# Order inside the stages of a macaron block (FFN, mamba, FFN) on one core: gate and up against down, norms, decays, final product

### Which function is being tuned?

```python
def ffn(x, gate, up, down):                 # I = 1792, each weight dequantized first
    return (silu(x @ gate.T) * (x @ up.T)) @ down.T

def mamba(x):                               # D = 1024, N = 16, K = 4, R = 32
    u, gate = split(x @ W_in.T)
    u = silu(causal_depthwise_conv(u, conv_w, K) + conv_b)
    dt, B, C = split(u @ Wx.T)              # each RMS-normed with its weight
    delta = softplus(dt @ Wdt.T + dt_bias)
    state_t = exp(delta_t * A) * state_{t-1} + (delta_t * u_t) * B_t     # D x N, over 512 steps
    y_t = sum_n state_t * C_t + u_t * D_param
    return (y * silu(gate)) @ W_out.T

x = x + 0.5 * ffn(layernorm(x))
x = x + mamba(layernorm(x))
x = x + 0.5 * ffn(layernorm(x))
```

### What does the change do?

Five orders are changed; no instruction is added or taken out, and PLAN stays as it is.

1. PE, FFN stages behind a mamba stage: gate and up of tile 2 (`gate_up(1, 0)`) are issued in front of `down(0, 0)`, the first that writes the accumulators. Other FFN stages keep their order.
2. POOL: a layer norm's power and shift are issued between the weighing and the additions of a duo, no longer behind both; a norm that isn't prepared a stage ahead gets this place in the last duo of the stage before.
3. ACT, mamba stages: the first duo's decays stand around the copies of the transposed rows and no longer around the first convolution input.
4. ACT, mamba stages: the scaled rows of the next stage are made behind the last `conv_out`, no longer in front of the one before it.
5. DVE, output stages: `gate` and `final` of a tile stand in front of all four scans of its duo, no longer behind the first two.

```diff
 # POOL
-            def duos(n):
-                for _ in range(n):
+            def duos(n, norm=None):
+                for i in range(n):
                     weigh_up_to(summed[0] + 3)
+                    if norm and i == n - 1:
+                        norm_rstd(norm)
                     add_up()
+                if norm and not n:
+                    norm_rstd(norm)
...
             def ffn(layer, c, nxt):
-                if stage not in PREPARED:
+                if stage == STAGES[0]:
                     norm_rstd(stage)
...
+                late = behind(stage) if behind(stage) not in PREPARED else None
                 for n in range(IT):
-                    duos(tiles[n])
-                    if n == 0 and nxt:
-                        norm_rstd(nxt)
+                    duos(tiles[n], {0: nxt, IT - 1: late}.get(n))
...
             def mamba(c, nxt):
-                if ("m", c) not in PREPARED:
-                    norm_rstd(("m", c))
                 duos(before)
                 for j in range(DT):
-                    duos(tiles[j])
-                    if j == NORM_AT:
-                        norm_rstd(nxt)
+                    duos(tiles[j], nxt if j == NORM_AT else None)
...
             def out(c, nxt):
-                if ("g", c) not in PREPARED:
-                    norm_rstd(("g", c))
+                late = behind(("g", c)) if behind(("g", c)) not in PREPARED else None
                 duos(before)
                 for n in range(DT):
-                    duos(tiles[n])
-                    if n == 0 and nxt:
-                        norm_rstd(nxt)
+                    duos(tiles[n], {0: nxt, DT - 1: late}.get(n))
 # ACT
             def mamba(c, nxt):
-                duos(min(before, 1))
+                duos(before)
                 if ("m", c) not in PREPARED:
                     normed(("m", c))
-                duos(max(before - 1, 0))
+                if tiles[0]:
+                    decay(0)
                 transposed(("m", c))
+                if tiles[0]:
+                    decay(1)
...
                     for j in range(DT + 1):
-                        if j < DT and tiles[j]:
+                        if 0 < j < DT and tiles[j]:
                             decay(0)
                         if j < DT:
                             conv_in(j)
-                        if j < DT and tiles[j]:
+                        if 0 < j < DT and tiles[j]:
                             decay(1)
-                        if j == NORM_AT + 2:
-                            normed(nxt)
                         if j:
                             conv_out(j - 1)
                         if j < DT and tiles[j]:
                             duos(tiles[j] - 1)
+                        if j == DT:
+                            normed(nxt)
 # DVE, output stages
                 for n in range(DT):
-                    parts(min(DUO * tiles[n], 2))
                     gate(n // 2, n % 2)
                     final(n // 2, n % 2)
-                    parts(max(DUO * tiles[n] - 2, 0))
+                    duos(tiles[n])
 # PE, FFN stages but the first
-                    down(0, 0, None)
-                    for it in range(1, last):
+                    if (layer, c) not in TAIL:
+                        down(0, 0, None)
+                    gate_up(1, 0, None)
+                    if (layer, c) in TAIL:
+                        down(0, 0, None)
+                    down(0, 1, None)
+                    gate_up(1, 1, None)
+                    down(1, 0, None)
+                    for it in range(2, last):
```

More of the change, by code:

```diff
@@ L445, in ffn @@
                 before, tiles = PLAN[stage]
-                if stage not in PREPARED:
+                if stage == STAGES[0]:
                     norm_rstd(stage)
-                if stage == STAGES[0]:
                     up_low(0, 0)
```

### Where does the old version spend its time?

One profiled execution on the slowest core, in us unless ns is written; L12 is line 12 of the kernel. 1 busy time (PEld: TensorE's weight loads), 2 busy tenths in 40 slices (PEclk: granted clock), 3 DMA queues, 4 the chain that ended last, 5 costly groups with the idle time before them and its releaser, 6 DMA issues. The chain is left out here.

```text
span 1008.4 us, 12715 instructions
## 1 busy us (share of the span) xinstructions
PE 828.9 (82%) x4296; PEld 574.3 (57%) x4296; DVE 723.4 (72%) x1298; ACT 424.5 (42%) x1018; POOL 675.5 (67%) x450
## 2 busy tenths in 40 slices
PE   3897779959699778859976799686899768999798
PEld 2665656637566445746644466475566446666565
DVE  5862629968569989777989699785499987962222
ACT  5421654336564435564443344364544434421100
POOL 3220029978679999958999699795599996940000
PEclk9998889969799989978999899777799888999799
DMA  9984220105110225410114201032101240004000
GB/s 310 330 277 170 82 85 1 43 11 167 34 39 4 61 80 163 115 44 1 42 69 130 69 26 43 26 88 55 59 26 43 84 147 1 1 7 141 1 1 21
DMA packets 45378, 78.02 MB, mean 77 GB/s; under 512 B 4449, under 2 KB 19041, under 8 KB 45313
## 3 DMA queue, kind: packets, MB, share of 16 engines
q1 hardware_dynamic: 40704, 60.43, 19.6%
q10 hardware_dynamic: 4608, 16.78, 4.9%
HBM read 72.87 MB, written 4.33 MB: 77 GB/s over the span
## 5 line engine op out<-in xcount | busy, mean ns | idle before, releaser
L404 POOL TENSOR_TENSOR scanbuf<-u,scanbuf 128x1024 f32<-128x1024 f32 x128 | 301.6, 2357 | 67.2 <-DVE st L837 46.4
L561 ACT ACTIVATE dA<-delta,a_sb 128x256 f32<-128x256 f32 x512 | 222.1, 469 | 228.7 <-DVE st L837 225.4
L1126 PE MATMUL acc<-wd,hT_f 128*128 128x512 f32 x448 | 222.3, 624 | 26.2 <-issue 13.1
L1112 PE MATMUL gu<-xT_f,wg 128*128 128x256 f16 x1344 | 179.8, 288 | 34.3 <-DVE xT_f L814 21.2
L1112 PEld LDWEIGHTS gu<-xT_f,wg 128*128 128x128 f16 x1344 | 137.2, 103 | 112.7 <-issue 69.1
L837 DVE TENSOR_TENSOR_SCAN st<-dA,carry,scanbuf 128x256 f32<-128x256 f32 x256 | 177.2, 742 | 28.4 <-POOL scanbuf L404 14.0
L837 DVE TENSOR_TENSOR_SCAN st<-dA,scanbuf 128x256 f32<-128x256 f32 x256 | 161.2, 682 | 48.7 <-ACT dA L561 25.5
L415 POOL TENSOR_TENSOR scanbuf<-scanbuf 128x512 f32<-128x512 f32 x128 | 162.5, 1270 | 18.5 <-DVE scanbuf L850 18.5
L1112 PE MATMUL gu<-xT_f,wu 128*128 128x256 f16 x1344 | 172.7, 280 | 0.0
L422 POOL TENSOR_TENSOR y<-y,scanbuf 128x512 f32<-128x512 f32 x128 | 162.3, 1268 | 10.9
L850 DVE TENSOR_TENSOR scanbuf<-st,scanbuf 128x1024 f32<-128x1024 f32 x128 | 156.7, 1224 | 5.1
(11 more groups left out here) (83 smaller groups left out, 665.9 us busy)
## 6 DMA issues: line engine op xcount, KB each, us to landing
stream<-in_wstream SPq DMA_DIRECT2D x96, 256.0 KB, 2.7
scanbuf<-bc_scratch ACTq DMA_DIRECT2D x32, 512.0 KB, 4.8
stream<-diag_scratch SPq DMA_DIRECT2D x24, 256.0 KB, 2.6
scanbuf<-in_gate_q SPq DMA_DIRECT2D x6, 512.0 KB, 5.6
scanbuf<-in_gate_s SPq DMA_DIRECT2D x6, 512.0 KB, 6.7
scanbuf<-in_up_q SPq DMA_DIRECT2D x6, 512.0 KB, 7.2
scanbuf<-in_up_s SPq DMA_DIRECT2D x6, 512.0 KB, 8.2
y<-in_down_q SPq DMA_DIRECT2D x12, 256.0 KB, 4.1
```

The costliest lines, as they stand in the source:

```text
L404: nc.gpsimd.tensor_tensor(wbuf[:, 2 * h:2 * h + 2, :, :], u2[:, c % 2, 2 * jj:2 * jj + 2, :].unsqueeze(2).to_broadcast([P, 2, QN, T]), bcr ...
L561: ins = nc.scalar.activation(dA[s][:, i, :], delta2[:, c % 2, 2 * jj + s, :], ACT.Exp, scale=a_sb[:, p, 2 * jj + s, QN * h + i:QN * h + i ...
L1112: ins = nc.tensor.matmul(gu[s][:, which, :], w[:, a, k, bass.ds(it * 256 + s * P, P)], xT16[:, b, k, :], start=(k == 0 and a == b), stop=( ...
L1126: ins = nc.tensor.matmul(acc[tt][:, :], hT[:, s, tt * P:(tt + 1) * P], tile(wd, it * 2 + s), start=starts, stop=ends)
```

### How fast was the old version?

| | |
|---|---|
| median of three runs | 1009.65 us (1006.08 to 1012.43) |
| the profiled execution | 1010.13 us, span 1008.4 us |
| PE busy | 828.9 us (82%) |
| DVE busy | 723.4 us (72%) |
| POOL busy | 675.5 us (67%) |
| ACT busy | 424.5 us (42%) |
| mean granted TensorE clock | 0.912 |

### What did the forecast say?

No one engine was the limit; hand-overs between stages cost, with PE, DVE and POOL 77 to 91% busy. Terms of 14, 5, 5, 8 and 1 summed to 33 us, halved to 16 off 1009.65: 994 us, range 982 to 1006.

### Faster or slower?

Run time went down by 2.9%.

The kernel after took 980.15 us (median of four runs, 979.2 to 985.21) against 1009.36 us before (also four runs, one more than the 1009.65 us above rests on): ratio 0.9711, 95% interval 0.9687 to 0.9734, 29.2 us less. The profiled execution took 979.29 us.

A forecast was written before the change was run, and what follows sets the result against it.

The forecast's parts named there:

- the halving: Whole kernel: of 33 us summed gains half, 16 us, was kept for overlap and for relieved engines running into POOL's pace.
- POOL's 4.9 us a duo: POOL's work for each duo, 2.36 + 1.27 + 1.27 us, which an engine relieved at a hand-over was said to soon run into.
- The mamba ends: Ends of three mamba stages: POOL earlier and the copy later save 2 to 3 us each, 8 us.
- Norms and decays at the starts of stages: Earlier norm power, two or three places, 5 us; decay before the copy starts DVE's scan 2 us sooner, three places, 5 us.
- The one place whose rows the prediction gives: End of (1,1): PE stood 9.08 us for normalized rows, 2 us to gain; DVE's scan, 4.78 us idle, 2 us sooner.
- Gate and up in front of down: FFN stages behind mamba stages: 3 us of matmuls fall into PE's wait, tanh some 4 us earlier; four places, about 14 us.
- The output stages: Gate and final leave PE's chain 1.4 us earlier, but DVE and POOL have the same work: 1 us.
- The feared other side: POOL waits for variances before additions, ten norms at 2.5 us; with only 15 us of gains kept, about 1020 us.

### Why the prediction missed: the halving, and one term at half its size

The prediction added five terms to 33 us, halved them because they would overlap and run into POOL's pace, and forecast 994 us. Measured were 980.15 us, 29.2 us below before. Each experiment named below is the kernel before with only the part of the change that is told, against the kernel before at 1011.56 or 1010.24 us in its own series.

**The main cause of the gain is the end of the mamba stages.** With only two orders changed there (POOL's power for the next layer norm in front of a duo's two additions, and ACT's scaled rows behind the last convolution output) the kernel took 994.8 us against 1010.24: 15.4 of the 29.2 us. Before, ACT had the scaled rows in front of the last two convolution outputs and stood 4.56, 5.21 and 6.34 us in the three stages for POOL's shift. Those outputs need nothing of the norm, but DVE's SiLU, PE's last two projections and the transposes all came behind them. From the start of the fourth-last of these projections (rows of `wx_sb`) to the transposes of the next stage PE took 8.54, 9.19 and 10.33 us; with the two orders changed, 4.24 in all three: 15.3 us saved, which is the measured gain. At the first of the three ends, before:

```profile
253.56 0.55 PE L1191 MATMUL acc<-wx_sb,u 128*128 128x64 f32 x4
...
257.28 1.52 ACT L513 ACTIVATE xn<-x,ln 128x512 f32<-128x512 f32 x2 [4.56 <-POOL ln L389]
...
260.05 2.26 PE L1191 MATMUL acc<-wx_sb,u 128*128 128x64 f32 x8 [3.76 <-DVE u L992]
...
262.10 1.91 PE L1085 MATMUL gu<-ident,xn 128*128 128x128 f32 x8
```

After the whole change:

```profile
249.60 0.55 PE L1197 MATMUL acc<-wx_sb,u 128*128 128x64 f32 x4
...
253.34 0.66 PE L1197 MATMUL acc<-wx_sb,u 128*128 128x64 f32 x4 [0.57 <-DVE u L991]
...
253.84 1.11 PE L1083 MATMUL gu<-ident,xn 128*128 128x128 f32 x8
```

The larger part is ACT's. In the kernel with all of POOL's orders changed and ACT's as before, the same three stretches took 5.83, 6.16 and 7.77 us, 8.3 us saved; with ACT's orders changed and POOL's as before, 4.57, 4.28 and 5.48 us, 13.7 saved. That kernel as a whole gained only 8.4 us, since part is lost elsewhere, above all at the start of mamba stage 2 (below).

**The halving was the step that failed.** The parts hardly overlap, and the stages behind mostly don't take the gains back. POOL's and ACT's orders together gave 18.1 us (13.5 to 20.7 by the interval), gate and up in front of down alone 7.6, and the final product in front of the scans alone 3.5: 29.2 in sum, the whole change's 29.2. That they agree so closely is luck, given that interval; that the parts add to far more than 16 us is not. It is luck as well that the 33 us before the halving come near 29.2: against what the parts gave, two terms were too large by 6.4 and 7.3 us and two too small by 7.4 and 2.5. With gate and up in front of down alone, the output stage behind the shortened FFN stage (1, 2) ran 44.47 us against 44.53, and (1, 3) 80.28 against 80.16; only the one behind (2, 0) was 0.9 us longer. One gain was given back: with the final product first alone (2, 0) took 87.59 us against 85.35. POOL's 4.9 us a duo were no limit on the sum, since POOL itself waited: its busy share was only 67% of the span, and in the stretch from 140 to 340 us it rose from 84 to 90% with the change. Overlap showed between two parts: POOL's orders alone (13.7 us) and ACT's orders alone (8.4 us) save in part the same wait at the mamba ends, where 8.3 and 13.7 us alone became 15.3 together; over the whole kernel it is 22.1 against 18.1.

**The terms, one by one:**

- The mamba ends were counted as 8 us and measured 15.4. The prediction took 2 to 3 us a stage, the time by which POOL's power moves forward, and that is what POOL's orders save there alone: 8.3 us. But with ACT's order turned as well the whole of ACT's wait leaves the path of the convolutions, and that was 4.56 to 6.34 us. The prediction names the 4.56; what was not asked is which work behind the wait needed its releaser.
- Norms and decays at the starts of stages were counted as 10 us and measured 2.7 (992.18 us with POOL's and ACT's orders all changed against 994.8 with those at the mamba ends alone, within the spread). The one place whose rows the prediction gives came out as forecast: PE's wait of 9.08 us became 6.55, and DVE's scan, which had stood 4.78 us, began 2.0 us sooner behind the transposes. That was multiplied over other stages. In mamba stage 2 the first decay in front of the copies costs: ACT stands 3.85 us for the scan before it, PE waits 3.74 us for the copy in place of 0.80, and the stage takes 43.17 in place of 39.41 us (the same two kernels). With the whole change it takes 45.74 us, more than the 44.36 before, although its end is 5 us shorter.
- Gate and up in front of down were counted as 14 us for four places and measured 7.6, nearly all of it in two. In (1, 2) the stage is 4.9 us shorter, more than the 3.5 forecast for each place, and in (2, 0) 2.2. In (1, 1) and (2, 1), where the scans of a new chunk begin, the hole only moves: in (2, 1) PE's 2.24 us in front of the first down product go, and 5.38 us appear behind it, because DVE stands 13.81 us for POOL and POOL 10.16 us for the load of B and C. In (1, 1) PE's 2.46 us go, and 2.80 us behind them become 6.52.
- The output stages were counted as 1 us, because DVE and POOL have the same work, and measured 3.5. DVE did have to wait on PE's chain once in output stage 0: its scans need decays that stand behind a tanh and so behind PE, 3.67 us before; with the final product first the wait was 2.80, and the last final product of the stage came 2.8 us earlier, counted from the stage's start.
- The feared other side, POOL idle for variances in front of additions that it used to do meanwhile, hardly came: with POOL's orders alone its waits for variances grew from 85.6 to 90.3 us in all, and the kernel took 13.7 us less. It waits in nine places in place of five, but the four new waits are short, 1.99 us the longest.

On the path of the softplus, the Trainium skill (ScalarE: Activation LUTs, section What ACT_TABLE_LOAD costs) gives about 1283 ns for a load and about 1380 ns for a drain at every switch of function set. The trace agrees with the load and shows no such drain here:

```profile
271.30 1.28 ACT L756 ACT_TABLE_LOAD   x1
...
272.59 1.57 ACT L756 ACTIVATE delta<-acc,dtb_sb 128x256 f32<-128x256 f32 x4
...
274.18 1.28 ACT L557 ACT_TABLE_LOAD   x1
...
275.47 0.88 ACT L557 ACTIVATE dA<-delta,a_sb 128x256 f32<-128x256 f32 x2
```

The first function behind a load starts 1.29 us after the load does, and the load starts 0.02 us behind the function before it, so a switch costs 1.3 us here. With that drain at the two switches between the first half of softplus and the end of its second, an estimate by the page, PE's hole of 2.46 us would have been up to 2.8 us longer.

What stays open: why (1, 1) took 91.8 us in some executions and 93.7 in others with nothing changed ahead of it; how much of the 2.7 us belongs to the norms and how much to the decays, since neither was run alone; and whether the new order without the decays in mamba stage 2 would be faster still; that wasn't tried.

### What carries over to other kernels?

When an engine with one ordered stream waits for another, ask of every instruction behind the wait whether it needs the releaser; the price of the order is the whole wait if those behind it feed the path, not the bit by which the releaser can be moved. Price a repeated hand-over at each of its places: of four alike here two gave nothing, and one of three with the decays lost. And halve a sum for overlap only where two terms name the same wait; waits in different stages added nearly in full here, though three engines were 77 to 91% busy.

### What was not expected of the hardware?

A wait of TensorE cost more than itself here. With POOL's and ACT's orders changed, eight matmuls at the start of mamba stage 2, behind an idle time of 3.74 us, took 3.42 us, and the clock granted in them was 0.57 of full speed, so they ran mostly at the lower of its two levels (1.2 GHz). With only the mamba ends changed they stood behind 0.80 us, and the same eight took 1.99 us at 1.00, the upper level (2.4 GHz). With the whole change the idle time there was 3.98 us and the eight took 3.78 us at 0.50; so did the next eight, behind only 0.85 us. The whole kernel's mean granted clock went from 0.912 to 0.925 with the change, and PE's busy time for the same matmuls from 828.9 to 817.1 us.
